# Spreading the output projection's 16 units evenly over the 16 head pairs of the next query quarter

## The chip, the cores and the metric

One Trainium2 chip, 8 of its cores. Each core runs the same program on its own batch element of x (8 x 2048 x 2048); nothing is exchanged between cores. The metric is the device time of the slowest core, in microseconds (us).

## What is computed

A transformer layer with pre-norm attention and a feed-forward part on dequantised 8-bit weights. Per core (one batch element, 2048 tokens, width 2048, 32 heads of 64):

```python
x = x + attn(layernorm(x), Wqkv, b_qkv, Wout, b_out)
x = x + ffn(layernorm(x), gate_w, gate_scale, up_w, up_scale, down_w, down_scale)

# attn
qkv = x @ Wqkv + b_qkv                  # 2048 x 6144
q, k = rope(q), rope(k)                 # first 32 of the 64 dims
scores = q k^T / 8, causal mask, softmax
out = (attn @ v) @ Wout + b_out
# ffn: W = (wq - 128) * scale
h = silu(x @ Wg^T) * (x @ Wu^T)         # 2048 x 8192
return h @ Wd^T
```

## The kernel before, in words

The program has three stages. Stage A makes q, k and v for all tokens and writes them to scratch memory. Stage B is attention, the output projection and the first residual. Stage C is the feed-forward part. The change is in stage B.

**Stage B.** The outer loop `for qg in range(4)` (L480) goes over quarters of 512 query tokens; the inner loop `for fc in range(16)` (L482) over head pairs. A quarter qg has `nkt = 4 * (qg + 1)` key tiles (4, 8, 12, 16), as the mask is causal. For each key tile kt TensorE makes the scores of both heads into one of two PSUM tiles `sAB` (L501 to L520), ScalarE exponentiates them into `ebAB` (L531 to L540), and TensorE multiplies by v into `oA` and `oB` (`av_emit`, L543 to L562). The products with v are issued with a lag of two key tiles (`while len(av_q) > 2`, L563).

**End of a head pair.** ScalarE copies `oA` and `oB` into one of two slots of `oc` (L581 to L584); it waits until that slot's previous user, two pairs back, has been normalised (`oc_rel`). The normalisation `attnorm` (L587 to L628) is emitted after the scores of kt 1 of the next pair: two reciprocals on VectorE (L599, L601), a write of the row to scratch memory and a broadcast read back, both on GpSimd's DMA queue (L605, L610), two multiplications on VectorE (L616, L621), and a DMA on SyncE's queue that moves the second head's result into the lower half of `attnout` (L626).

**The projection.** After the 16 pairs of a quarter, 32 loads of `Wout` tiles into `wobuf` (L630 to L636) go into GpSimd's queue, and only behind them the normalisation of the last pair (L637 to L639). Then 16 closures `wout_unit` are made (L702). A unit (u = 0 to 15) makes one 128 x 512 tile of the projection: 17 matmuls into one of two PSUM tiles `pw` (L664, L668), an add of the residual on VectorE (L675), a load of that residual tile `xresb` and a store of the sum, both on GpSimd's queue (L660, L680). Ahead of its matmuls TensorE waits (L654 to L656) for the values that the counters had when the closures were made: `att_ev`, VectorE's last multiplication of the quarter's last pair, and `att_h2`, the DMA of L626 of the same pair. Units 3 and 7 are followed by 16 more loads each of `wobuf` (L685 to L694). The units of quarters 0, 1 and 2 are run inside the next quarter, at kt 3 of its head pairs (L568 to L571). Those of quarter 3 are run one after another at the end of the stage (L704 to L706).

Every engine runs its own list of instructions in the order in which the program emits them. The loads of q, k and v (`load_job`) are issued on SyncE's queue two pairs ahead (L486), behind the DMA of L626 of the pair before.

Of the kernel before, what the change touches and what calls it, by code (L numbers as in the profile page):

```python
# [28 lines left out]
def _build(phases=3.0, dbg=False):  # L29
# [387 lines left out]
    with contextlib.ExitStack() as sb:  # L417
# [40 lines left out]
        wout_units = []  # L458
# [21 lines left out]
        for qg in range(NQG):  # L480
            nkt = 4 * (qg + 1)
            for fc in range(FC):  # L482
# [8 lines left out]
                for kt in range(nkt):  # L491
# [73 lines left out]
                    if kt == 1 and att_pend[0] is not None:  # L565
                        att_pend[0]()
                        att_pend[0] = None
                    if kt == 3 and wout_units and fc >= 4:  # L568
                        wout_units.pop(0)()
                        if fc in (6, 8, 10, 12) and wout_units:  # L570
                            wout_units.pop(0)()  # L571
                while av_q:
                    av_q.pop(0)()
                av_last = mm.n
# [68 lines left out]
            def wout_unit(qg=qg, u=None, att_ev=att_ev, att_h2=att_h2,  # L643
# [58 lines left out]
            wout_units = [  # L702
                (lambda u=u, f=wout_unit: f(u=u)) for u in range(16)]
# [316 lines left out]
```

How the kernel before makes its waits and increments, by code:

```python
    def wait(e, ctr, val=None):  # L71
        v = ctr.n if val is None else val
        if v <= 0 or waited[e].get(ctr, -1) >= v:
            return
        waited[e][ctr] = v
        sem = ctr.sem
        ops[e].append(lambda eng, sem=sem, v=v: eng.wait_ge(sem, v))
# [5 lines left out]
    def emit(e, fn, inc=None):  # L83
        if e == "vector":
            wait("vector", ev, ev.n)
            if inc is None:
                inc = ev
        if inc is None:
            ops[e].append(fn)
            return None
        inc.n += inc.step
        sem, st = inc.sem, inc.step
        ops[e].append(lambda eng, fn=fn, sem=sem, st=st: fn(eng).then_inc(sem, st))
        return inc.n
```

## Time and profile before

| | |
|---|---|
| median of 3 runs | 6040.92 us (6032.97 to 6102.47) |
| profiled execution | 5535.05 us |
| its span, slowest core (core 2) | 5533.2 us |
| spans of the eight cores | 5466.9 to 5533.2 us |
| mean granted TensorE clock, core 2 | 0.913 |
| TensorE matmul busy | 4610.5 us, 83% |
| VectorE busy | 1805.1 us, 33% |
| ScalarE busy | 1108.2 us, 20% |
| GpSimd busy | 2002.5 us, 36% |

Busy shares are averages over three stages that have different limits. In the part that the change touches, the quarters 1 to 3 of stage B, the copies of `oA` (line L581), one in each head pair, serve as a clock: the time from one to the next is the time of one head pair.

### The profile page before, as it was taken

Reading aid. Unit: us, or ns where it says so; the run is one execution under the profiler, and the core shown is the slowest. Engines: PE = TensorE matmul, PEld = TensorE weight load, DVE = VectorE, ACT = ScalarE, POOL = GpSimd, SP = SyncE. Lnnn points to the kernel's source line nnn. Section 1 sums busy time; section 2 is a strip of 40 time slices with the busy share of each in tenths; the row PEclk is TensorE's granted clock in tenths of the full one; section 3 lists DMA queues with packets and bytes.
Section 4 is the critical chain, followed back from the end, with each engine's and each line's share of the span. In section 5 each row is a group of like instructions: output and inputs, shape, how many; then the busy total and the mean of one; then the engine's idle time right before and its main releaser. Section 6 shows DMA issues by size and latency. Waiting matters only on the chain.

```text
span 5533.2 us, 59637 instructions; the slowest of 8 cores (5466.9 to 5533.2 us)
## 1 busy us (share of the span) xinstructions
PE 4610.5 (83%) x20699; PEld 2014.8 (36%) x21072; DVE 1805.1 (33%) x2637; ACT 1108.2 (20%) x1395; POOL 2002.5 (36%) x3784
## 2 busy tenths in 40 slices
PE   4668889954776878855999889999899998899997
PEld 2233333321322323322444344444344443344443
DVE  4645551154444443313332212332123321133301
ACT  1200000043556686621110101111001110011000
POOL 1011101001122111133666445665456654566643
PEclk8789999955888999977999999999999999999999
DMA  4233324313445554354666556665566656666655
GB/s 96 68 69 57 52 49 61 49 48 73 92 94 108 114 113 93 87 109 130 153 152 152 152 141 164 153 152 149 155 167 152 152 129 166 156 153 153 153 138 140
DMA packets 768744, 656.38 MB, mean 119 GB/s; under 512 B 266416, under 2 KB 731456, under 8 KB 764224
## 3 DMA queue, kind: packets, MB, share of 16 engines
q0 software_dynamic: 522592, 503.77, 39.6%
q1 hardware_dynamic: 245856, 148.78, 10.3%
q8 instruction: 171, 2.80, 0.2%
q14 instruction: 125, 1.02, 0.1%
HBM read 446.53 MB, written 58.98 MB: 91 GB/s over the span
## 4 chain that ended last, share of the span: by engine, by line
PE 47%; DMA 4%; DVE 1%; issue 1%; SPq 0%; POOL 0%; ACT 0%; DVEq 0%; ACTq 0%; POOLq 0%
PE pu L826 16%; PE pg L826 15%; PE pu L920 8%; PE pg L920 7%; DMA x1b<-x_scr 3%; PE psh L875 1%; DVE outst L948 1%; POOL wgub L97 0%; SPq L97 0%; PE psh L778 0%; DVE outst L944 0%; PE ptp L763 0%; DVE gl L834 0%; DVE usb L847 0%; DMA wgub<-wu_t 0%
## 5 line engine op out<-in xcount | busy, mean ns | idle before, releaser
L826 PE MATMUL pg<-xn2f,wgub 128*128 128x512 bf16 x4016 | 901.6, 382 | 37.5 <-DVE outst L948 16.6
L826 PE MATMUL pu<-xn2f,wgub 128*128 128x512 bf16 x4012 | 889.4, 379 | 5.1 <-DMA wgub<-wu_t 0.6
L316 PE MATMUL pq<-wbuf,xnf 128*128 128x512 bf16 x2997 | 736.5, 401 | 90.4 <-DVE xnf L301 48.0
L97 POOL DMA_DIRECT2D wgub<-wd_t x1024 | 542.0, 591 | 557.5 <-PE pu L920 439.7
L97 POOL DMA_DIRECT2D wgub<-wg_t x1024 | 542.0, 591 | 426.1 <-PE pg L826 368.5
L97 POOL DMA_DIRECT2D wgub<-wu_t x1024 | 542.1, 592 | 348.5 <-PE pu L826 299.9
L826 PEld LDWEIGHTS pg<-xn2f,wgub 128*128 128x128 bf16 x4096 | 402.6, 98 | 527.2 <-issue 54.3
L826 PEld LDWEIGHTS pu<-xn2f,wgub 128*128 128x128 bf16 x4096 | 400.6, 98 | 484.6 <-issue 3.3
L920 PE MATMUL pg<-wgub,h_sb 128*128 128x512 bf16 x2006 | 460.0, 385 | 35.9 <-DVE outst L948 33.8
L839 ACT ACTIVATE sil<-gl,gs_sb 128x512 f32<-128x512 f32 x256 | 184.5, 722 | 1512.2 <-DVE gl L834 1512.2
L598 DVE RECIPROCAL rdbuf<-oc 1x512 bf16<-1x512 f32 x128 | 428.0, 3344 | 153.8 <-ACT oc L583 142.8
L920 PE MATMUL pu<-wgub,h_sb 128*128 128x512 bf16 x2003 | 454.4, 381 | 23.9 <-DVE outst L948 21.5
L316 PEld LDWEIGHTS pq<-wbuf,xnf 128*128 128x128 bf16 x3072 | 303.7, 102 | 458.1 <-issue 174.3
L538 ACT ACTIVATE ebAB<-sAB,consts 128x1024 bf16<-128x1024 f32 x384 | 429.4, 1207 | 176.3 <-PE sAB L518 176.2
L97 POOL DMA_DIRECT2D wbuf<-wqkv x192 | 101.7, 620 | 878.1 <-PE psT L361 682.0
L834 DVE TENSOR_TENSOR gl<-pg,hsr 128x512 f32<-128x512 f32 x256 | 177.1, 692 | 656.7 <-PE pg L826 656.0
L847 DVE TENSOR_TENSOR usb<-pu,hsr 128x512 f32<-128x512 f32 x256 | 177.1, 692 | 539.2 <-PE pu L826 539.2
L665 PE MATMUL pw<-wobuf,attnout 128*128 128x512 bf16 x982 | 257.8, 421 | 103.0 <-DVE o1st L675 65.9
L515 PE MATMUL sAB<-qbuf,kbuf 64*128 64x512 bf16 x384 | 146.8, 418 | 214.5 <-ACT ebAB L538 168.0
L920 PEld LDWEIGHTS pg<-wgub,h_sb 128*128 128x128 bf16 x2048 | 201.5, 99 | 282.1 <-issue 52.7
L920 PEld LDWEIGHTS pu<-wgub,h_sb 128*128 128x128 bf16 x2048 | 200.1, 98 | 269.1 <-issue 32.9
L97 POOL DMA_DIRECT2D rb_scr<-rdbuf x64 | 33.5, 524 | 729.0 <-DVE rdbuf L598 574.7
(91 smaller groups left out, 3632.1 us busy)
## 6 DMA issues: line engine op xcount, KB each, us to landing
wgub<-wg_t POOLq DMA_DIRECT2D x1024, 128.0 KB, 2.4
wgub<-wu_t POOLq DMA_DIRECT2D x1024, 128.0 KB, 2.5
wgub<-wd_t POOLq DMA_DIRECT2D x1024, 128.0 KB, 2.4
wobuf<-wout POOLq DMA_DIRECT2D x256, 128.0 KB, 8.4
wbuf<-wqkv POOLq DMA_DIRECT2D x192, 128.0 KB, 8.9
xbuf<-x SPq DMA_DIRECT2D x16, 1024.0 KB, 5.3
xresb<-x POOLq DMA_DIRECT2D x64, 256.0 KB, 3.7
x_scr<-o1st POOLq DMA_DIRECT2D x64, 256.0 KB, 3.1
```

The source lines that it names most:

```text
L97: return emit(e, lambda eng, o=out_ap, i=in_ap: eng.dma_start(o, i), ctr)
L316: emit("tensor", lambda e, d=dcc, t=tt, w=wslot, p=par: e.matmul(pq[p][:, :], xnf[:, d, t * P:(t + 1) * P], wbuf[:, w, d, :], start=(d == ...
L515: emit("tensor", lambda e, k=kap, s=ssl, q=qflat: e.matmul(sAB[s][:, 0:512], k[0:64, :], q[0:64, :], start=True, stop=True, skip_group_che ...
L538: exAB = emit("scalar", lambda e, s=s2, b=e4: e.activation(ebAB[:, b, 0:1024], sAB[s][:, 0:1024], AF.Exp, bias=C_NEG4, scale=C_8TH), es)
L598: return e.reciprocal(dst, src)
L665: e.matmul(ps, attnout[:, a, d, t * P:(t + 1) * P], wobuf[:, w, d, :], start=(d == 0), stop=False), None)
L826: mmv = emit("tensor", lambda e, d=dcc, i=icl, s=slot, ps=ps: e.matmul(ps[:, :], wgub[:, s, d, i * P:(i + 1) * P], xn2f[:, d, :], start=(d ...
L834: gv = emit("vector", lambda e, ps=ps, p=ppar: e.tensor_add(gl[:, p, :], ps[:, :], hsr[:, :]), ev)
L839: sv = emit("scalar", lambda e, p=ppar, il=icl, ic=ic: e.activation(sil[:, il, :], gl[:, p, :], AF.Silu, scale=gs_sb[:, ic:ic + 1]), es)
L847: uv = emit("vector", lambda e, ps=ps, p=ppar: e.tensor_add(usb[:, p, :], ps[:, :], hsr[:, :]), ev)
L875: hs2_mm = emit("tensor", lambda e, i=ic: e.matmul(psh[:, :], ones_sb[:, :], h_sb[:, i, :], start=(i == 0), stop=(i == 63)), mm if ic == 6 ...
L920: lambda e, i=i, il=icl, w=wsl, t=ts, pd=pd: e.matmul(pd[:, :], h_sb[:, i, t * P:(t + 1) * P], wdb[:, w, il, :], start=(i == 0), stop=(i = ...
```

## The change

The condition under which a unit of the last quarter's projection is run loses its bound on fc, and the second unit at fc 6, 8, 10 and 12 goes. Before, pairs 0 to 3 of a quarter ran no unit, pairs 6, 8, 10 and 12 two, the other eight one. After it each of the 16 pairs runs one: unit u at pair u. The count of units, what each does, and all other lines stay as they are.

```diff
@@ -565,10 +565,8 @@
                     if kt == 1 and att_pend[0] is not None:
                         att_pend[0]()
                         att_pend[0] = None
-                    if kt == 3 and wout_units and fc >= 4:
+                    if kt == 3 and wout_units:
                         wout_units.pop(0)()
-                        if fc in (6, 8, 10, 12) and wout_units:
-                            wout_units.pop(0)()
                 while av_q:
                     av_q.pop(0)()
                 av_last = mm.n
```

## Rows read from the trace of the kernel before

**Rows 1.** The page, part 2: TensorE busy in tenths, 40 slices of 138 us

```profile
PE   4668889954776878855999889999899998899997
```

**Rows 2.** Timeline of ScalarE, line L581, quarters 1, 2, 3: start us, us, engine, line

```profile
1337.35 0.59 ACT L581 ACTIVATE oc<-oA 65x512 f32<-65x512 f32 x1 [1.35 <-PE oB L556]
...
1405.29 0.59 ACT L581 ACTIVATE oc<-oA 65x512 f32<-65x512 f32 x1 [1.35 <-PE oB L556]
1421.38 0.59 ACT L581 ACTIVATE oc<-oA 65x512 f32<-65x512 f32 x1 [0.57 <-PE oB L556]
...
1639.97 0.59 ACT L581 ACTIVATE oc<-oA 65x512 f32<-65x512 f32 x1 [0.57 <-PE oB L556]
1655.64 0.59 ACT L581 ACTIVATE oc<-oA 65x512 f32<-65x512 f32 x1 [0.57 <-PE oB L556]
...
1726.48 0.59 ACT L581 ACTIVATE oc<-oA 65x512 f32<-65x512 f32 x1 [0.57 <-PE oB L556]
1746.65 0.59 ACT L581 ACTIVATE oc<-oA 65x512 f32<-65x512 f32 x1 [0.57 <-PE oB L556]
...
1985.32 0.59 ACT L581 ACTIVATE oc<-oA 65x512 f32<-65x512 f32 x1 [0.57 <-PE oB L556]
2005.84 0.59 ACT L581 ACTIVATE oc<-oA 65x512 f32<-65x512 f32 x1 [0.57 <-PE oB L556]
...
2067.70 0.59 ACT L581 ACTIVATE oc<-oA 65x512 f32<-65x512 f32 x1 [0.57 <-PE oB L556]
...
2118.25 0.59 ACT L581 ACTIVATE oc<-oA 65x512 f32<-65x512 f32 x1 [0.57 <-PE oB L556]
2146.93 0.59 ACT L581 ACTIVATE oc<-oA 65x512 f32<-65x512 f32 x1 [0.57 <-PE oB L556]
...
2385.35 0.59 ACT L581 ACTIVATE oc<-oA 65x512 f32<-65x512 f32 x1 [0.57 <-PE oB L556]
```

**Rows 3.** TensorE's waits, 1370 to 2385: us in total, times, longest us

```profile
PE sAB L515 <- DMA kbuf<-k_scr: 46.1, 2, 24.8
PE pw L665 <- DVE o1st L675: 24.3, 7, 11.4
```

**Rows 4.** Timeline of TensorE: last product ahead of kt 3's place, pair 0; last row: stage's end

```profile
1327.93 0.63 PE L556 MATMUL oB<-ebAB,vbuf 128*65 128x512 bf16 x1
...
1644.57 0.63 PE L556 MATMUL oB<-ebAB,vbuf 128*65 128x512 bf16 x1
...
1990.42 0.63 PE L556 MATMUL oB<-ebAB,vbuf 128*65 128x512 bf16 x1
...
2415.47 4.71 PE L665 MATMUL pw<-wobuf,attnout 128*128 128x512 bf16 x13 [30.28 <-DMA attnout<-stg]
```

**Rows 5.** Timeline of VectorE: last multiplication of a quarter's last pair, and two others

```profile
1371.41 0.68 DVE L621 TENSOR_TENSOR stg<-oc,repsb 64x512 bf16<-64x512 f32 x1
...
1655.30 6.79 DVE L598 RECIPROCAL rdbuf<-oc 1x512 bf16<-1x512 f32 x2
1687.97 0.68 DVE L621 TENSOR_TENSOR stg<-oc,repsb 64x512 bf16<-64x512 f32 x1
...
2018.21 0.68 DVE L621 TENSOR_TENSOR stg<-oc,repsb 64x512 bf16<-64x512 f32 x1
...
2412.27 0.68 DVE L621 TENSOR_TENSOR stg<-oc,repsb 64x512 bf16<-64x512 f32 x1
2421.24 0.69 DVE L675 TENSOR_TENSOR o1st<-pw,xresb 128x512 f32<-128x512 f32 x1 [8.29 <-PE pw L668]
```

**Rows 6.** Timeline of GpSimd at the end of quarter 0

```profile
1332.68 17.00 POOL L97 DMA_DIRECT2D wobuf<-wout  x32
...
1366.73 0.54 POOL L97 DMA_DIRECT2D repsb<-rb_scr  x1 [16.55 <-DMA rb_scr<-rdbuf]
```

**Rows 7.** Stretches: us, busy (x) of PE, PEld, DVE, ACT, POOL, PEclk, DMA share, GB/s

```profile
1352.00:1377.00 25.00, 0.36 (x2) 0.16 (x4) 6.07 (x4) 1.08 (x2) 0.54 (x1) 0.50 0.65 112
1377.00:1405.00 28.00, 24.22 (x80) 8.49 (x76) 13.80 (x8) 18.52 (x26) 2.06 (x4) 0.56 0.25 64
```

## The prediction

> **What bounds the kernel now.** I read the page's slices first, to find the part that the change touches, then the copies of line L581 as a clock of the head pairs, then TensorE's waits, and last the timelines of the engines around the start of each quarter. The slices show TensorE at 9 or 8 tenths in stage C, and at 4 to 8 between about 1100 and 2500 us [rows 1]: that is stage B, and its gaps are what this change can close or open. Nothing of stages A and C is touched.
>
> A head pair with one unit takes 16.1 us in quarter 1 (1405.29 to 1421.38), 20.2 us in quarter 2 (1726.48 to 1746.65) [rows 2]. In quarter 3 the twelve pairs 4 to 15 take 317.7 us (2067.70 to 2385.35) with 16 units. Its four pairs with two units take 28.7 to 29.9 us each (one stands there, 2118.25 to 2146.93; I take 29.5), so the eight with one average (317.7 - 118)/8 = 24.9 us.
>
> TensorE's waits hold two rows to note [rows 3]. Two waits for `kbuf` of 46.1 us in sum (24.8 and 21.3) stand at the third pair of quarters 1 and 2: the key load is queued on SyncE behind the DMA of the last pair's normalisation, and that is late. Seven waits of a unit for VectorE's `o1st` (24.3 us) say that units in pairs of two, and units behind the 16 loads, find their PSUM tile still full.
>
> Why is the last pair's normalisation late? Its two small DMAs stand in GpSimd's queue behind 32 loads of `wobuf`. These take 17.0 us to issue, and then the 2 KB write takes another 16.55 us until the read behind it can start [rows 6]. The last multiplication ends at 1371.41 + 0.68 = 1372.1, 1688.6 and 2018.9 us in the three quarters [rows 5].
>
> **The change part by part.** *What is moved ahead of its data.* Unit 0 goes from pair 4 to kt 3 of pair 0. TensorE's list there reads: scores of kt 2 and 3, products of kt 0 and 1, then the unit, whose waits name the last multiplication and the DMA of L626 of the pair just ended. TensorE comes to that place at 1328.6, 1645.0 and 1990.9 us (start of the last product ahead of it, plus what it takes to pass) [rows 4]. The data is there 2.5 us after the multiplication's end: in the stage's tail, where the same unit 0 directly follows its own quarter, VectorE ends at 2412.95 and TensorE starts at 2415.47 [rows 4, 5]. So it is released at 1374.6, 1691.1 and 2021.4. The waits would be 46.0, 46.1 and 30.5 us. The tail's own wait of 30.28 us is the third of these, seen [rows 4]. Queued behind the waiting unit are pair 0's remaining scores and products; ScalarE stands still for want of scores, and with it the pairs 0 and 1. The second wait depends on the backlog L with which VectorE comes to the last pair: its reciprocals start at 1655.30, 15.3 us after the copy at 1639.97 [rows 2, 5]. Where that lag is about 1 us the wait is 30.5, so it is 30.8 + L.
>
> *What this takes away.* The waits for `kbuf`, 24.8 and 21.3 us, go: the keys come at the same time, and TensorE now comes to them over 20 us later. In quarter 3 there was no such wait, and nothing is got back.
>
> *A unit after such a wait.* In the tail the unit's 17 matmuls and the start of the add behind them take 2421.24 - 2415.47 = 5.8 us [rows 4, 5], of which I take 5.4 for TensorE. Nothing of it is hidden, as ScalarE has done its exponentials during the wait.
>
> *Units in pairs of two taken apart.* Their price goes, and each pair gets the price of a pair with one unit. In quarter 1 the pairs 4 to 15 took 234.7 us (1405.29 to 1639.97) [rows 2]; twelve at 16.1 take 193.2. This is large because VectorE's and GpSimd's round of normalise, load, add, store is there the tighter loop. The 16 loads behind units 3 and 7 remain and delay that loop each time; after the long wait it starts without backlog, so I expect the first to be covered and give the second 2 us (bounds: 0, and the 24.3 us of [rows 3]). I set L at the end of quarter 1 to 12 (bounds 1 and 15.3).
>
> *The sum.* Quarter 1 counts from the absolute time: 1374.6 + 5.4 + the rest of pair 0 (1337.35 - 1328.6 = 8.8) + 15 x 16.1 + 2 = 1632.3, where it was 1639.97: -7.7. Quarter 2: 5.0 to the unit's place, 42.8 wait, 5.4, rest of the pair 1655.64 - 1645.0 = 10.6, 15 x 20.2 = 303: 366.8 where it was 345.4: +21.4. Quarter 3: 5.6 + 30.5 + 5.4 + 14.9 (2005.84 - 1990.9) + 15 x 24.9 = 429.9 where it was 400.0: +29.9. Together +43.6, say +44. The quarter's own units at the tail, and stage C, cost the same.
>
> Against the profiled execution, 5535 us (its span 5533.2 and 1.9 around it), this is 5579. The median of the runs is 506 us higher, and the profile doesn't show why. Taken as a plain shift +44 gives 6085; stretched with the time, +48 gives 6089. I say 6087.
>
> *The clock.* In the gap of 25 us that is there now the granted clock is 0.50, which is the 1.2 GHz level, and over the 28 us behind it 0.56 [rows 7]. So work after such a gap is slow for a while, and my 5.4 us holds only the unit itself. The Trainium skill ("TensorE: Matmul & The Clock Gate", Part 1) says that the clock falls to its lower level after an idle stretch and that a kernel should leave no such gaps: a rule against this change. The trace agrees on the fall [rows 7]. By the rule the new gap in quarter 3 would add slow work that my sum leaves out; by my sum it adds nothing beyond the unit.
>
> **The rivals.** *A, backlog.* The 16 loads behind units 3 and 7 come closer to the start, and the loop of VectorE and GpSimd doesn't recover. Then TensorE waits for `o1st` as now (24.3 us) in quarter 1, and L stays 15.3: 22 + 3 more, +69, 6110. For it: the loop is near the pair's time in quarter 1. Against it: most waits sit where two units follow each other.
>
> *B, the clock.* All three restarts run a pair at half speed. Behind the first two that is so already [rows 7]; new is quarter 3, and in quarter 1 the units among slow pairs. One pair of 15 us at half speed costs up to 15 us more: +59, 6100. This is also the time that the skill's rule gives, as worked out from these rows.
>
> *C, faster.* The wait at kt 3 isn't paid: the last pair's data is there when TensorE comes, or what waits is hidden. Then what is left is the spreading: the sum without the three waits beyond what is lost today (46.0 - 24.8, 42.8 - 21.3, 30.5, together 73.2) is 44 - 73 = -29: 6012. It decides from the point where the new waits in sum stay under about 75 us instead of 119. For it: the two waits for `kbuf` are already there, from the same cause. Against it: the tail shows the wait in full, with the same queue order, and TensorE can't pass the unit.
>
> *D, nothing measurable beyond that.* The spacing works but its gain and the waits even out within 10 us: 6041. It would need L near 1 (-11), and the units of quarter 3 hidden behind exponentials, which they are not now (24.9 against 20.5 without a unit, 1985.32 to 2005.84 [rows 2]).
>
> **How the numbers follow.** Forecast 60%, A 12%, B 15%, C 6%, D 7%. The bounds of the parts (L from 1 to 15.3: -11 to +3; the backlog -2 to +22; the restarts 0 to +15) put the forecast's own cases between 6070 and 6127; with D the range is 6040 to 6130, which leaves out C and the sum of A and B. The three runs of before themselves spread over 70 us. Faster by over 2% (below 5920, 2% being about what a measurement of this kernel can tell from no change) needs more than C: 2%. Slower by over 2% (above 6162) needs A and B together and more of the same: 8%. Within 2%: 90%.
>
> **What would show it.** In the profile after, TensorE's waits should hold three of a unit (`pw`, L665) for the DMA into `attnout` inside the quarters, of 46, about 43 and 30 us, besides the tail's 30, and the two for `kbuf` should be gone. The pairs should be even: 16, 20 and 25 us. The waits for `o1st` should fall from 24 us to under 5. The copies of L581 should show quarter 1's last pair a little earlier than 1640 us, and quarter 3's at about 2429 instead of 2385. A first wait well under 40 us would make me wrong towards faster; waits for `o1st` in quarter 1 above 10 us, or pairs above 30 us in quarter 3, towards slower.

## The result, and the profile after

The changed kernel takes 1.0108 times the time of the one before (95% interval 1.0079 to 1.0137). On about 5525 us, which before took in the runs that are compared, that is 60 us more (44 to 76). The forecast was +44 to +48 us. In more than half of the runs of either kernel some cores had a lower TensorE clock and took longer; the ratio leaves these out, and they explain the medians of all runs (6032.28 us after, 6008.86 us before) and the 506 us between before's profile and its median. The changed kernel's rows here are of core 2 (mean clock 0.913, as in before), and its means are over the cores 0 to 3 (0.908 to 0.913), as the cores 4 to 7 of its profiled execution had 0.874 to 0.879.

The lines below L568 have moved up by two: L579 is the copy of `oA` that was L581, L663 the unit's matmuls (L665), L619 the last multiplication (L621). First the waits of TensorE from the last copy of quarter 0 to the last copy of quarter 3: us in total, times, longest.

```profile
core 2 of [0, 1, 2, 3, 4, 5, 6, 7], span 5515.3 us
...
PE pw L663 <- DMA attnout<-stg: 107.1, 3, 42.9
PE pw L663 <- issue: 6.6, 30, 0.2
PE pw L663 <- ACT ebAB L538: 1.5, 7, 0.2
```

The two waits for `kbuf` and the seven for `o1st` of [rows 3] are gone. In their place stand three waits of unit 0 for the DMA into `attnout`. Here they are one by one, in TensorE's timeline with VectorE's last multiplication ahead of each. These rows answer to [rows 4, 5].

```profile
1319.12 0.68 DVE L619 TENSOR_TENSOR stg<-oc,repsb 64x512 bf16<-64x512 f32 x1
1322.33 4.71 PE L663 MATMUL pw<-wobuf,attnout 128*128 128x512 bf16 x15 [38.27 <-DMA attnout<-stg]
...
1613.41 0.68 DVE L619 TENSOR_TENSOR stg<-oc,repsb 64x512 bf16<-64x512 f32 x1
1616.61 6.03 PE L663 MATMUL pw<-wobuf,attnout 128*128 128x512 bf16 x15 [42.86 <-DMA attnout<-stg]
...
1966.43 0.68 DVE L619 TENSOR_TENSOR stg<-oc,repsb 64x512 bf16<-64x512 f32 x1
1969.69 5.29 PE L663 MATMUL pw<-wobuf,attnout 128*128 128x512 bf16 x15 [25.94 <-DMA attnout<-stg]
```

TensorE starts 2.5 to 2.6 us after each multiplication's end, as in the tail of before. ScalarE's copies show what this does to a pair, as [rows 2] did:

```profile
1278.19 0.59 ACT L579 ACTIVATE oc<-oA 65x512 f32<-65x512 f32 x1 [8.54 <-DVE stg L619]
1333.29 0.59 ACT L579 ACTIVATE oc<-oA 65x512 f32<-65x512 f32 x1 [0.57 <-PE oB L556]
1347.79 0.59 ACT L579 ACTIVATE oc<-oA 65x512 f32<-65x512 f32 x1 [0.57 <-PE oB L556]
...
1568.98 0.59 ACT L579 ACTIVATE oc<-oA 65x512 f32<-65x512 f32 x1 [0.57 <-PE oB L556]
1633.15 0.59 ACT L579 ACTIVATE oc<-oA 65x512 f32<-65x512 f32 x1 [0.57 <-PE oB L556]
...
1938.55 0.59 ACT L579 ACTIVATE oc<-oA 65x512 f32<-65x512 f32 x1 [0.57 <-PE oB L556]
1989.87 0.59 ACT L579 ACTIVATE oc<-oA 65x512 f32<-65x512 f32 x1 [0.57 <-PE oB L556]
2014.67 0.59 ACT L579 ACTIVATE oc<-oA 65x512 f32<-65x512 f32 x1 [0.57 <-PE oB L556]
...
2365.73 0.59 ACT L579 ACTIVATE oc<-oA 65x512 f32<-65x512 f32 x1 [0.57 <-PE oB L556]
```

The first pair of each quarter now takes 55.1, 64.2 and 51.3 us; the others take 14.5 to 17.1, 18.7 to 21.6 and 24.4 to 26.0. The quarters take 290.8, 369.6 and 427.2 us on this core, where core 2 of before took 317.3, 345.4 and 400.0. As cores differ, the table gives means: the time from the last copy of one quarter to the last of the next (quarter 0 from its first), and for the tail from the last copy of quarter 3 to the last matmul of its last unit. All of them are differences of two such rows.

| kernel (cores) | quarter 0 | quarter 1 | quarter 2 | quarter 3 | tail | sum, less before |
|---|---|---|---|---|---|---|
| before (8) | 197.6 | 311.4 | 344.5 | 398.2 | 142.0 | 0 |
| after (4) | 198.2 | 300.4 | 372.8 | 428.4 | 142.8 | +49 |
| e1_start1 (8) | 197.7 | 296.6 | 357.3 | 406.8 | 142.4 | +7 |
| e2_start2 (8) | 197.4 | 298.2 | 343.9 | 396.4 | 142.1 | -16 |
| e3_norm_first (8) | 197.5 | 314.5 | 337.7 | 396.6 | 155.8 | +8 |
| e4_even_early (8) | 203.6 | 296.8 | 356.5 | 418.3 | 142.0 | +24 |
| e5_spread_even (8) | 211.9 | 278.2 | 354.9 | 415.0 | 144.3 | +11 |
| e6_spread_start1 (8) | 213.6 | 275.1 | 332.4 | 397.4 | 144.8 | -30 |
| e7_spread_late (8) | 212.8 | 322.1 | 324.7 | 384.1 | 143.4 | -7 |
| e9_mix (8) | 214.4 | 275.9 | 334.0 | 384.9 | 143.2 | -41 |
| e11_spread_old_again (8) | 212.0 | 300.6 | 323.3 | 398.0 | 143.6 | -16 |

The change lost 28 us in quarter 2 and 30 in quarter 3 and won 11 in quarter 1: +47, and 1 to 2 elsewhere in the stage. Split in two, the first pair of each quarter became longer by 44, 52 and 33 us, and the other 15 pairs together became shorter by 55, 24 and 3 us: all of the loss is in the pair that holds the wait. As a check on the +49: over all eight cores and the runs that are compared, the spans of the changed kernel average 5553 us. Those of before, from its runs beside the experiments, average 5502 us on two chips and 5516 on a third: +51 and +37.

### The profile page after: what moved, and what is told of

Its sections match the earlier page's. It is cut to its first block, busy times and chain, and to the rows that moved or that the text cites. A ratio compares the mean times of both kernels' runs of the same rounds, so it can differ in the third digit from the quotient of the medians.

```text
span 5796.7 us, 59625 instructions; the slowest of 8 cores (5515.3 to 5796.7 us)
## 1 busy us (share of the span) xinstructions
PE 4821.7 (83%) x20687; PEld 2064.8 (36%) x21072; DVE 1805.0 (31%) x2637; ACT 1107.2 (19%) x1395; POOL 1998.8 (34%) x3784
## 4 chain that ended last, share of the span: by engine, by line
PE 50%; DMA 3%; DVE 1%; issue 1%; SPq 0%; ACT 0%; POOL 0%; DVEq 0%; ACTq 0%; POOLq 0%
PE pu L824 17%; PE pg L824 16%; PE pu L918 8%; PE pg L918 7%; DMA x1b<-x_scr 3%; PE psh L873 1%; DVE outst L946 1%; PE psh L776 0%; SPq L97 0%; DVE outst L942 0%; PE ptp L761 0%; POOL wgub L97 0%; DVE gl L832 0%; DMA x1buf<-x_scr 0%; DVE usb L845 0%
## 5 line engine op out<-in xcount | busy, mean ns | idle before, releaser
L824 PE MATMUL pg<-xn2f,wgub 128*128 128x512 bf16 x4016 | 973.8, 404 | 40.3 <-DVE gl L832 22.6
L824 PE MATMUL pu<-xn2f,wgub 128*128 128x512 bf16 x4012 | 968.9, 403 | 5.8 <-DMA wgub<-wu_t 0.2
L824 PEld LDWEIGHTS pg<-xn2f,wgub 128*128 128x128 bf16 x4096 | 419.9, 103 | 584.8 <-issue 306.2
L824 PEld LDWEIGHTS pu<-xn2f,wgub 128*128 128x128 bf16 x4096 | 419.2, 102 | 545.5 <-issue 265.7
L918 PE MATMUL pg<-wgub,h_sb 128*128 128x512 bf16 x2006 | 505.1, 412 | 35.2 <-DVE outst L946 32.7
L918 PE MATMUL pu<-wgub,h_sb 128*128 128x512 bf16 x2003 | 501.5, 409 | 18.6 <-DVE outst L946 15.2
L663 PE MATMUL pw<-wobuf,attnout 128*128 128x512 bf16 x970 | 267.0, 436 | 204.6 <-DMA attnout<-stg 152.6
L918 PEld LDWEIGHTS pg<-wgub,h_sb 128*128 128x128 bf16 x2048 | 211.9, 104 | 315.4 <-issue 199.6
```

What stands on the lines that cost most here:

```text
L663: e.matmul(ps, attnout[:, a, d, t * P:(t + 1) * P], wobuf[:, w, d, :], start=(d == 0), stop=False), None)
L824: mmv = emit("tensor", lambda e, d=dcc, i=icl, s=slot, ps=ps: e.matmul(ps[:, :], wgub[:, s, d, i * P:(i + 1) * P], xn2f[:, d, :], start=(d ...
L918: lambda e, i=i, il=icl, w=wsl, t=ts, pd=pd: e.matmul(pd[:, :], h_sb[:, i, t * P:(t + 1) * P], wdb[:, w, il, :], start=(i == 0), stop=(i = ...
```

## The experiments

The theory (W): the change loses its time where unit 0, and with it all of TensorE's list, waits for the last pair's normalisation, and nowhere else; that is late (Q) because its two small DMAs stand behind 32 loads. The rival theory (S): the even spacing is what costs.

**The start moved, one pair and two.** The whole edit of e1_start1; e2_start2 has `fc >= 2` and `(8, 12)`:

```diff
-                    if kt == 3 and wout_units and fc >= 4:
+                    if kt == 3 and wout_units and fc >= 1:
                         wout_units.pop(0)()
-                        if fc in (6, 8, 10, 12) and wout_units:
+                        if fc in (8,) and wout_units:
```

> Units start at pair 1 instead of pair 0, and pair 8 runs two; the rest as after. Theory W (the time is lost where unit 0 waits for the last pair's normalisation): TensorE comes to unit 0 one pair without a unit later, 14.3, 15.7 and 20.5 us in quarters 1 to 3, so the waits of 38 to 51, 43 to 51 and 26 to 30 us seen in the changed kernel shrink to about 27, 30 and 8; the `kbuf` waits stay away. In sum about 50 us less than the changed kernel, which is the time of before within 10 us: ratio to before 0.998 to 1.002. Rival theory S (what costs is the even spacing itself: a unit in every pair, the 16 loads behind units 3 and 7 come early): a start one pair later changes next to nothing, ratio 1.008 to 1.012, and the pairs behind the first, not the first, hold the time.

> Units start at pair 2; pairs 8 and 12 run two. Theory W: the keys of pair 2 come some 2 us after the multiplication that unit 0 waits for, so unit 0 waits for nothing, and the two waits for `kbuf` of 20 to 25 us stand again as in before. What is left of the change is two second units less per quarter: about 10 us in quarter 1, 1 to 2 in each of the others. Ratio to before 0.996 to 0.999. Theory S: between before and after, 1.004 to 1.008.

Measured: 0.9999 (0.9941 to 1.0057) and 0.9966 (0.9896 to 1.0036). TensorE's waits between the same copies, first e1_start1, then e2_start2:

```profile
core 2 of [0, 1, 2, 3, 4, 5, 6, 7], span 5538.1 us
...
PE pw L665 <- DMA attnout<-stg: 71.8, 3, 34.0
```

```profile
core 2 of [0, 1, 2, 3, 4, 5, 6, 7], span 5511.5 us
...
PE sAB L515 <- DMA kbuf<-k_scr: 46.2, 3, 23.3
```

One pair later, the three waits are 72 us instead of 107; two pairs later no unit waits for `attnout`, and the waits for `kbuf` are back. The stage follows: +49, +7, -16 us. The units are as evenly spaced in e1_start1 as in the changed kernel but for one pair, so S falls. That the interval of e2_start2 reaches over 1 leaves open whether it beats before; the copies of its one profiled execution say so (-16 us, 13 of them in quarter 1, where two second units less are run).

**The normalisation ahead of the loads.** The kernel before, with the call for the last pair moved; the loads between are cut short here.

```diff
+            if att_pend[0] is not None:
+                att_pend[0]()
+                att_pend[0] = None
             for og_p in range(2):
                 ...
-            if att_pend[0] is not None:
-                att_pend[0]()
-                att_pend[0] = None
```

> The kernel before, but the normalisation of a quarter's last pair is issued ahead of the 32 loads of `wobuf`; the units stand where they stood. Theory Q (the normalisation is late only because its two small DMAs stand behind the loads): its broadcast read is issued some 27 us sooner, the two `kbuf` waits (38 to 48 us in sum over the cores) are gone, and the stage's tail keeps a wait of 25 to 30 us, now for the loads. Sum -40 us or so: ratio 0.991 to 0.995. Rival P (the loads delay whatever comes behind them): now pair 0's normalisation is late, and its wait moves to pair 2's copy or pair 3's keys: ratio 0.998 to 1.002.

Measured: 1.0027 (1.0000 to 1.0054), just above the 1.002 of the rival P, and its mechanism is what the trace shows. Timelines of GpSimd and ScalarE, core 6, at the end of quarter 0:

```profile
1318.32 0.53 POOL L97 DMA_DIRECT2D repsb<-rb_scr  x1 [1.59 <-DMA rb_scr<-rdbuf]
1318.84 16.94 POOL L97 DMA_DIRECT2D wobuf<-wout  x32
1335.49 0.79 POOL L97 DMA_DIRECT2D rb_scr<-rdbuf  x1
1355.72 0.54 POOL L97 DMA_DIRECT2D repsb<-rb_scr  x1 [19.45 <-DMA rb_scr<-rdbuf]
```

```profile
1294.54 0.59 ACT L581 ACTIVATE oc<-oA 65x512 f32<-65x512 f32 x1 [8.53 <-DVE stg L621]
1309.19 0.59 ACT L581 ACTIVATE oc<-oA 65x512 f32<-65x512 f32 x1 [1.35 <-PE oB L556]
1323.06 0.59 ACT L581 ACTIVATE oc<-oA 65x512 f32<-65x512 f32 x1 [3.71 <-DVE stg L621]
1360.25 0.59 ACT L581 ACTIVATE oc<-oA 65x512 f32<-65x512 f32 x1 [9.14 <-DVE stg L621]
```

The last pair's broadcast is now issued ahead of the loads (1318.32), so it is on time. But pair 0's write stands behind them, and the read waits 19.45 us for it. The long pair is no longer pair 1 (29 to 35 us on the cores of before) but pair 2 (1360.25 - 1323.06 = 37.2 us). Where the loads stand decides which normalisation is late; moving the block doesn't shorten it. The tail took 14 us more, which P had not foreseen: its first unit now waited 33 to 39 us for the loads.

**Half the loads moved away.** e4_even_early is the changed kernel with slot 0 loaded at pair 13, and the last pair's normalisation ahead of the loads of slot 1 (the 16 loads are cut short here):

```diff
+                if fc == 13:
+                    ... 16 loads of wobuf slot 0
...
+            if att_pend[0] is not None:
+                att_pend[0]()
+                att_pend[0] = None
-            for og_p in range(2):
+            for og_p in (1,):
```

> The changed kernel (a unit in each pair from pair 0), but the 16 loads of `wobuf` slot 0 are issued at pair 13 of the quarter and only the 16 of slot 1 at its end, behind the last pair's normalisation. Theory Q: unit 0 waits only for the normalisation's own chain: the backlog (about 15 us in quarter 1, 5 to 15 in quarter 2, 1 in quarter 3) plus 11.5 us (two reciprocals 6.8, two DMAs 5, two multiplications 1.5, the DMA to `attnout` 2.5, less 5 us until TensorE comes there): about 26, 20 and 12 us instead of 40 to 45, 43 to 51 and 26 to 30, and the tail's 30 becomes 12. So 65 to 75 us less than the changed kernel, ratio to before 0.994 to 0.998. If the waits of unit 0 don't shrink, the loads are not what makes the normalisation late, and the ratio stays 1.008 or above.

Measured: 1.016 (1.0015 to 1.031, from two runs that are 56 us apart), in the stage +24 us: a miss. The stage is 25 us better than the changed kernel's, where 65 to 75 were expected. The waits shrank to 29 to 33, 29 to 33 and 17 to 18 us, where 26, 20 and 12 were expected. Three things were missing in the expectation. First, the DMA into `attnout` is slower now (timelines of GpSimd, VectorE and TensorE, core 2, quarter 3):

```profile
1989.87 8.52 POOL L97 DMA_DIRECT2D wobuf<-wout  x16
1993.79 0.68 DVE L625 TENSOR_TENSOR stg<-oc,repsb 64x512 bf16<-64x512 f32 x1
2001.40 6.03 PE L669 MATMUL pw<-wobuf,attnout 128*128 128x512 bf16 x15 [17.71 <-DMA attnout<-stg]
```

6.9 us lie between the multiplication's end and TensorE's start (6.2 to 8.1 us over the cores and quarters), where it was 2.5: SyncE's small DMA, on a queue of its own, travels while GpSimd's 16 loads do. The Trainium skill ("Trainium Kernel Development and Optimization", Key Constraints) says that the DMAs issued by SyncE, ScalarE and GpSimd all run on the same 16 DMA engines and interleave; these 6.9 us agree. Second, the 16 loads at pair 13 delay the normalisations there: 6 us in quarter 0, and in quarter 1 a pair of 22 to 26 us instead of 16 on seven of the eight cores. Third, the tail was to lose 18 us of its wait; the wait fell from 26 to 30 us to 22 to 24, and the tail took 142.0 us where it had taken 142.8.

**No block of loads.** In e5_spread_even 4 loads stand behind each unit (`wo_part`); both slots are loaded at the stage's start. Parts of the edit:

```diff
+        wo_pref[0] = wo_part(0, 0, 0, n=16)
+        wo_pref[1] = wo_part(1, 1, 0, n=16)
         load_job(0)
...
+                if 3 <= u <= 6:
+                    wo_ld[0] = wo_part(0, 2, u - 3)
+                if 7 <= u <= 10:
+                    wo_ld[1] = wo_part(1, 3, u - 7)
+                if 11 <= u <= 14 and qg < NQG - 1:
+                    wo_pref[0] = wo_part(0, 0, u - 11)
```

> The changed kernel's units (one in each pair from pair 0), and no block of loads of `wobuf` anywhere in quarters 0 to 3: both slots are loaded at the start of the stage, and from then on 4 loads stand behind each unit (or, for slot 1, in pairs 0 to 3). Only the 16 loads of slot 1 ahead of the tail stay a block. Theory Q: unit 0 waits for the normalisation's bare chain, 11.5 us plus the backlog: 26 us in quarter 1, 13 to 25 in quarter 2, 13 in quarter 3 and 17 to 23 in the tail (the changed kernel: 38 to 44, 43 to 51, 26 to 30 and 26 to 32), and the waits for `o1st` behind the blocks go too. Some 65 to 80 us less than the changed kernel: ratio to before 0.993 to 0.997. If the waits stay at 30, 31 and 17 us as with half the loads moved, it isn't the loads.

> As e5_spread_even, with the units from pair 1 and two in pair 8. Theory W: TensorE comes one pair later to unit 0, so its waits fall to about 12, 5 and 0 us; the double costs 5 to 10 us in quarter 1 and 1 in the others. About 25 us less than e5_spread_even: ratio to before 0.988 to 0.992.

> As e5_spread_even, but each unit stands at the last key tile of its pair instead of at kt 3, so unit 0 comes 8.7, 10.6 and 15 us later. Theory W: its waits are about 17, 7 and 0 us, there is no double, ratio 0.988 to 0.992. If the place at the pair's end costs more than at kt 3 (the last products and the copy of `oA` stand behind the unit and the next pair's exponentials wait), the pairs become longer than 16, 20 and 25 us and the ratio is above e5_spread_even's.

> The kernel before with only the loads spread as in e5_spread_even; the units stand as before (from pair 4, pairs 6, 8, 10 and 12 with two). Theory Q: the two `kbuf` waits (38 to 48 us) are gone, the waits for `o1st` in quarter 1 fall by 10 to 20 us, the tail's wait by 8 to 12: ratio to before 0.986 to 0.990. It also says whether the even spacing is worth anything once the loads no longer stand in the way: if it is, e6 or e7 are below this one.

e5_spread_even: unit 0's three waits are 65.3 us (26.5 the longest) on core 1, near the 52 to 64 of the bare chain. The quarters 1 to 3 are 53 us shorter than in the changed kernel, the stage 38: quarter 0 is 14 us longer. There the first normalisation meets the 32 loads of the start (timeline of GpSimd, core 2):

```profile
1134.04 0.54 POOL L97 DMA_DIRECT2D repsb<-rb_scr  x1 [16.82 <-DMA rb_scr<-rdbuf]
```

Its read waits 16.8 us for the write instead of 1.6, the third pair takes 22.7 us on that core where it took 8.3 in before, and the later pairs of the quarter take 14 us each in both kernels, so nothing makes up for it. The expected ratio was missed by that term and by the tail, which did not become shorter: behind its first wait stand two more of 10 to 12 us for the loads. In time the kernel is no better than before (one run of 5553 us, against 5541 and 5542 us of before on the same chip).

e6_spread_start1: on core 1 the waits of a unit for `attnout` fall to 16.1 us in sum (9.5 and 6.6). It took 5488 to 5512 us in four runs, where before took 5541 and 5542 on the same chip: 0.992, at the end of what was expected. For an interval the same kernel ran again as e10_start1_again:

> The kernel of e6_spread_start1 once more, for a ratio with an interval: 0.990 to 0.994.

Measured: 0.9934 (0.9898 to 0.9969), as expected.

e7_spread_late: the units at the pair's last key tile make quarters 2 and 3 shorter, by 8 and 13 us even against e6_spread_start1, but quarter 1 is 44 us longer than in e5_spread_even (322.1 against 278.2). It took 5527 to 5536 us in three runs, 0.998 of before instead of the 0.988 to 0.992 expected: a miss. Both directions are in the trace of core 1. In quarter 3 a pair takes 2246.42 - 2222.49 = 23.9 us, where at kt 3 it took 24.9:

```profile
2222.49 0.59 ACT L592 ACTIVATE oc<-oA 65x512 f32<-65x512 f32 x1 [4.22 <-PE oB L567]
...
2241.88 3.62 PE L671 MATMUL pw<-wobuf,attnout 128*128 128x512 bf16 x16
...
2246.42 0.59 ACT L592 ACTIVATE oc<-oA 65x512 f32<-65x512 f32 x1 [4.22 <-PE oB L567]
```

In quarter 1 a pair takes 18.3 to 19.9 us instead of 14.5 to 17.3. A possible reason is that the loop of VectorE and GpSimd is the tighter one there and the add of a unit at the pair's end comes late in it; no run tried that. The stretch 1500 to 1600 us of core 1 also shows a granted clock of 0.69, where e6_spread_start1 has 0.91 (us, busy of PE, PEld, DVE, ACT, POOL, PEclk, DMA share, GB/s; first e7_spread_late, then e6_spread_start1):

```profile
1500.00:1600.00 100.00, 85.34 (x302) 30.93 (x299) 44.66 (x27) 50.60 (x73) 22.45 (x42) 0.69 0.46 98
```

```profile
1500.00:1600.00 100.00, 81.73 (x367) 32.85 (x365) 52.03 (x31) 64.74 (x90) 25.80 (x48) 0.91 0.57 121
```

Fewer matmuls in the same time, each longer. Whether the pace or the clock comes first there isn't settled.

e8_spread_old took 5518 us in one run against the same 5541 and 5542 (0.996, where 0.986 to 0.990 was expected: a miss). The same kernel again as e11_spread_old_again:

> The kernel of e8_spread_old once more, for its pairs and a ratio. By its first trace quarters 1 to 3 take about 300, 322 and 397 us and quarter 0 some 13 us more than before, as the 32 loads at the start of the stage hold back the first normalisation: ratio 0.992 to 0.997.

Measured: 0.9972 (0.9948 to 0.9997), at the end of what was expected. Without the block of loads the old spacing wins 32 us in quarters 1 to 3 and gives 14 back in quarter 0. The first expectation, 0.986 to 0.990, left out these 14 and a wait for the spread loads themselves (23.4 us in three waits on core 1). The longest of them stands in pair 12 of quarter 1, which runs units 11 and 12 and takes 39 to 42 us; unit 12 needs loads that are issued behind unit 10, one pair before (e11_spread_old_again, core 1):

```profile
1550.09 6.50 PE L673 MATMUL pw<-wobuf,attnout 128*128 128x512 bf16 x16 [15.73 <-DMA wobuf<-wout]
```

This wait is 16 to 20 us over the cores. Less it, pair 12 takes 21 to 24 us, and the other pairs with two units in that quarter take 18 to 28.

**The two good places together.** e9_mix: quarter 1 as e6_spread_start1, quarters 2 and 3 as e7_spread_late.

> The loads spread as in e5_spread_even. Quarter 1 runs its units as e6_spread_start1 (from pair 1 at kt 3, two in pair 8), quarters 2 and 3 as e7_spread_late (from pair 0, at the last key tile). By the copies of `oA` in those two runs quarter 1 should take about 272 us, quarter 2 326, quarter 3 384: 982 together, against 1001 in e6_spread_start1 and 1053 in before. Less 19 us than e6_spread_start1: ratio to before 0.986 to 0.991. If the units at the pair's end only shift work into the next pair, quarters 2 and 3 are no shorter than 332 and 397.

Measured: 0.9921 (0.9889 to 0.9953). This is faster than before, and so than the changed kernel; whether it also beats e10_start1_again (0.9934) the two intervals leave open, and only the stage's sums say so (-41 against -30 us in e6_spread_start1). Quarter 3 came as expected (384.9), quarter 2 at 334 instead of 326, and the ratio is a little above the range. What was missed is unit 0's wait in quarter 2, 9 to 20 us over the cores where e7_spread_late had 4 to 5.

## Why the prediction was right, point by point

**The waits.** Forecast 46.0, 42.8 and 30.5 us, 119 in sum; measured 38.3, 42.9 and 25.9 on core 2 (107), and 40.9, 46.8 and 28.2 on the mean of the cores 0 to 3 (116). The mechanism is as forecast: the same place, the same releaser, and nothing hidden. Two sizes in it were off.

The first is the backlog L, the time from a quarter's last copy to the last reciprocals. At the end of quarter 1 it was set to 12; the traces show 13.0 on core 2, and 16.7, 16.3 and 14.4 on the cores 0, 1 and 3. The second stood in the 30.8 of "30.8 + L" as if it were fixed: how long the 2 KB write takes behind the 32 loads, which was 10.5 us at the place in before's trace that the 30.8 comes from. The end of quarter 1 in the changed kernel, for core 2 and then core 0 (timelines of VectorE, GpSimd and TensorE):

```profile
1581.95 6.79 DVE L596 RECIPROCAL rdbuf<-oc 1x512 bf16<-1x512 f32 x2
1609.62 0.54 POOL L97 DMA_DIRECT2D repsb<-rb_scr  x1 [9.25 <-DMA rb_scr<-rdbuf]
```

```profile
1611.90 0.59 ACT L579 ACTIVATE oc<-oA 65x512 f32<-65x512 f32 x1 [0.57 <-PE oB L556]
1628.56 6.79 DVE L596 RECIPROCAL rdbuf<-oc 1x512 bf16<-1x512 f32 x2
1660.41 0.54 POOL L97 DMA_DIRECT2D repsb<-rb_scr  x1 [13.39 <-DMA rb_scr<-rdbuf]
1668.11 5.35 PE L663 MATMUL pw<-wobuf,attnout 128*128 128x512 bf16 x16 [51.43 <-DMA attnout<-stg]
```

Core 2: L = 1581.95 - 1568.98 = 13.0 and 30.8 + L = 43.8, with 42.9 measured and a write of 9.25 us. Core 0: L = 16.7 and 30.8 + L = 47.5, with 51.4 measured and a write of 13.4 us. On core 1 the sum is 2.5 us short (write 13.7), on core 3 it is 1.7 us too long (write 9.2). Quarter 2 became +28 instead of +21: 4 us of the difference are this wait, 1 to 2 the 15 pairs behind it (304.7 us instead of 303), and 1 that core 2 of before, on which the forecast was counted, took 345.4 us where the mean was 344.5.

**What goes away.** Both waits for `kbuf` went, as forecast, and e2_start2 brought them back. The waits for `o1st` went to nothing in the quarters; forecast was under 5 us, and rival A, the backlog, had 24.

**The spreading.** Quarter 1 won 11 us (forecast 7.7), quarter 3 lost 30.2 (forecast 29.9; the 24.9 us of its pairs is 24.96 by the prediction's own division, and 25.0 was measured). In quarter 1 this is in part luck. It came out at 300.4 us where the forecast had 309.6: the wait was 5 us shorter, as the write behind the loads took 9.6 to 14.6 us instead of the 16.55 of core 2 of before, the longest of its eight cores, and the quarter's pairs took 4 us less. But core 2 of before was also the slowest there, 317.3 us against a mean of 311.4, and the two errors cancel but for 3 us. The 16 loads behind unit 7, to which the forecast gave 2 us, show on two of the four cores: pair 9 took 24.2 and 23.5 us on the cores 0 and 1, and 16.8 and 17.1 on 2 and 3. So the sum was 47 against 44, and the whole kernel's +60 (44 to 76) holds both. The rest may be the spread of the cores: the time is that of the slowest of eight, and the start of stage B alone varies from 1079 to 1117 us over the cores of before.

**The clock, rival B.** It fell as forecast and came back soon. Core 2 of the changed kernel, in and behind the wait of quarter 3:

```profile
1943.00:1969.00 26.00, 0.75 (x2) 0.00 (x0) 4.92 (x4) 1.00 (x1) 10.79 (x21) 0.50 0.90 145
1970.00:1990.00 20.00, 17.53 (x78) 6.64 (x78) 0.69 (x1) 13.32 (x17) 0.55 (x1) 0.91 0.30 70
1991.00:2015.00 24.00, 19.56 (x88) 7.58 (x89) 8.75 (x5) 17.82 (x21) 2.15 (x4) 0.93 0.29 79
```

0.50 in the gap, 0.91 in the 20 us behind it and 0.93 after that. The Trainium skill's rule against gaps, which the prediction cites, agrees with the fall. The slow pair that rival B priced, from the rows of quarter 1 and not from the page, isn't there: the first pair of quarter 3, less its wait, takes 25.3 us on the mean of the cores 0 to 3, where the forecast had 25.9.

The prediction looked only at the restart of [rows 7]. Before has others, and they differ. The 20 us behind the `kbuf` wait of quarter 1, behind that of quarter 2, and behind the tail's wait (core 2 of before):

```profile
1377.00:1397.00 20.00, 16.22 (x54) 5.22 (x50) 10.04 (x5) 14.23 (x18) 1.52 (x3) 0.59 0.29 74
1694.00:1714.00 20.00, 15.26 (x65) 5.17 (x62) 9.60 (x5) 17.57 (x21) 2.06 (x4) 0.76 0.39 103
2416.00:2436.00 20.00, 16.69 (x68) 6.62 (x68) 2.08 (x3) 1.91 (x1) 2.17 (x4) 0.93 0.43 146
```

Where a unit's 17 matmuls stand first, as in the tail, the mean clock of these 20 us is 0.76 to 0.93 behind all twelve waits of the changed kernel's cores 0 to 3. Where a head pair's scores and products stand first it is 0.50 to 0.59 in quarter 1 of before, and 0.76 to 0.83 in quarter 2. So the tail's row spoke against rival B ahead of the result. What in the work behind a gap makes the difference was not tried.

**Rivals C and D.** Neither the hidden wait nor the even outcome came. C's direction exists, though: in e6_spread_start1, where the loads no longer stand in a block, the waits are nearly gone and the stage is 30 us shorter than before's.

## What to carry to other kernels

A unit of work that an in-order engine runs ahead of its data stops everything behind it. So for each piece that is moved forward, compare the moment when the engine comes to it with the moment when its last input lands, the backlog of the producing engines included. Here one pair later was worth 42 us.

A block of large loads in the queue of a small, urgent DMA makes whatever stands behind it late. Moving the block moves the stall to the next in line; cutting it into pieces between the urgent ones takes the stall away, at the price of the place where the first block must still go.

## What the runs showed of the hardware

- A write of 2 KB behind 32 loads of 128 KB in one queue landed 8 to 24 us after the loads' issue had ended (9.00, 16.55 and 19.45 us in the changed kernel, before and e3_norm_first until the read behind it could start), against 1.6 us alone.
- The DMA into `attnout`, from another queue, took 4.4 us longer while 16 loads ran (6.9 against 2.5 us from the end of the multiplication to TensorE's start).
- TensorE's granted clock was 0.50 in a gap of 26 us. Over the 20 us behind such gaps it was 0.91 where a unit's 17 matmuls came first (0.76 to 0.93 over the cores), and 0.59 and 0.76 behind two gaps where a head pair's scores and products did.
